# A layernorm fused into a large fp32 product: the first 20 tiles of the first column group rearranged

**Profiler page.** One profiled execution on the slowest core, in us unless ns is written; L12 is line 12 of the kernel. 1 busy time (PEld: TensorE's weight loads), 2 busy tenths in 40 slices (PEclk: granted clock), 3 DMA queues, 4 the chain that ended last, 5 costly groups with the idle time before them and its releaser, 6 DMA issues.

```text
span 790.8 us, 14894 instructions
## 1 busy us (share of the span) xinstructions
PE 783.2 (99%) x4728; PEld 689.9 (87%) x4728; DVE 762.0 (96%) x687; ACT 524.8 (66%) x858; POOL 557.9 (71%) x285
## 2 busy tenths in 40 slices
PE   9999999999999999999999999999999999999998
PEld 7888999999888888888888888888888888888886
DVE  7999989888999999999999999999999999999998
ACT  5899988886665556566576656655667655665562
POOL 4433333332386889999959669999996768999994
PEclk9999999999999999999999999999999999999999
DMA  9999999999999999999999999999999999999991
GB/s 354 388 404 412 385 358 348 334 342 345 329 348 336 356 374 361 354 365 365 363 340 343 336 333 402 356 363 353 360 370 335 342 343 350 398 368 360 352 345 54
DMA packets 51825, 277.27 MB, mean 351 GB/s; under 512 B 4368, under 2 KB 18448, under 8 KB 19024
## 3 DMA queue, kind: packets, MB, share of 16 engines
q1 hardware_dynamic: 51792, 276.84, 95.3%
HBM read 272.63 MB, written 4.19 MB: 350 GB/s over the span
## 4 chain that ended last, share of the span: by engine, by line
PE 85%; DVE 7%; issue 3%; DMA 3%; ACT 1%; SPq 0%; POOL 0%; DVEq 0%; ACTq 0%
PE sums L880 56%; PE sums L856 28%; DVE sums L649 3%; DMA adj_raw<-in_adj_dram 3%; DVE adj_lo L631 2%; DVE x_sb L673 1%; PE sums L922 1%; PE sums L937 0%; SPq L220 0%; DMA x_sb<-in_x_dram 0%; ACT adj_hi L378 0%; ACT h_all L363 0%; ACT h_all L346 0%; ACT h_fixed L383 0%; DVE stats L581 0%
## 5 line engine op out<-in xcount | busy, mean ns | idle before, releaser
L295 POOL TENSOR_TENSOR deg_pool<-deg_pool,adj_raw 128x512 f32<-128x512 f32 (+1 forms) x252 | 531.0, 2107 | 207.3 <-DVE adj_lo L631 120.4
L378 ACT ACTIVATE adj_hi<-adj_raw 128x1536 fp32r<-128x1536 f32 (+1 forms) x256 | 366.9, 1433 | 244.3 <-PE sums L880 233.4
L631 DVE TENSOR_TENSOR adj_lo<-adj_raw,adj_hi 128x1536 fp32r<-128x1536 f32 (+1 forms) x256 | 437.2, 1708 | 20.7 <-ACT adj_hi L378 18.6
L880 PE MATMUL sums<-adj_hi,h_fixed 128*128 128x512 f32 (+1 forms) x1536 | 411.3, 401 | 1.4 <-ACT h_fixed L383 1.3
L856 PEld LDWEIGHTS sums<-h_all,adj_raw 128*128 128x128 f32 x2304 | 291.9, 191 | 19.3 <-issue 0.8
L880 PEld LDWEIGHTS sums<-adj_hi,h_fixed 128*128 128x128 f32 x1536 | 265.5, 189 | 44.4 <-ACT h_fixed L383 1.3
L649 DVE TENSOR_TENSOR sums<-adj_raw,sums 128x1024 f32<-128x1024 f32 x248 | 302.2, 1219 | 0.1
L856 PE MATMUL sums<-h_all,adj_raw 128*128 (+1 forms) x2304 | 298.6, 275 | 0.5 <-DMA adj_raw<-in_adj_dram 0.3
L880 PE MATMUL sums<-adj_lo,h_fixed 128*128 128x512 f32 (+1 forms) x768 | 212.0, 383 | 0.3
L880 PEld LDWEIGHTS sums<-adj_lo,h_fixed 128*128 128x128 f32 x768 | 139.8, 188 | 30.3 <-DVE adj_lo L631 1.8
L383 ACT ACTIVATE h_fixed<-h_all 128x256 fp32r (+1 forms) x254 | 101.3, 402 | 0.0
(11 more groups left out here) (48 smaller groups left out, 104.7 us busy)
## 6 DMA issues: line engine op xcount, KB each, us to landing
adj_raw<-in_adj_dram SPq DMA_DIRECT2D x256, 1024.0 KB, 5.8
out_dram<-x_sb SPq DMA_DIRECT2D x3, 1024.0 KB, 8.6
x_sb<-in_x_dram SPq DMA_DIRECT2D x2, 768.0 KB, 9.7
x_sb<-in_x_dram SPq DMA_DIRECT2D x3, 384.0 KB, 12.6
out_dram<-x_sb SPq DMA_DIRECT2D x6, 128.0 KB, 1.9
x_sb<-in_x_dram SPq DMA_DIRECT2D x1, 256.0 KB, 2.8
out_dram<-x_sb SPq DMA_DIRECT2D x1, 256.0 KB, 2.4
x_sb<-in_x_dram SPq DMA_DIRECT2D x1, 0.5 KB, 9.5
```

The source lines that it names most:

```text
L295: nc.gpsimd.tensor_tensor(part, part, adj_cols, ALU.add).then_inc(pool_added, 1)
L378: nc.scalar.activation(adj_hi[:, s, 0:split_cols(g)], adj_raw[:, slot(g, i, k, RAW), 0:split_cols(g)], ACT.Copy).then_inc(hi_ready, 1)
L631: nc.vector.tensor_tensor(adj_lo[:, s, 0:cols], adj_raw[:, raw, 0:cols], adj_hi[:, s, 0:cols].bitcast(F32), ALU.subtract).then_inc(lo_read ...
L880: mm = nc.tensor.matmul(sums[:, SPLIT_BANK0 + b, 0:w], weights, moving[:, s, c:c + w], start=first and p == 0, stop=last and p == 2, skip_ ...
```

**Starting point.**

| what | value |
|---|---|
| time, median of 3 runs | 792.36 us (792.04 to 792.56) |
| the profiled execution: time, span | 792.61 us, 790.8 us |
| busy over the span: PE, VectorE (DVE), ScalarE (ACT), GpSimd (POOL) | 783.2, 762.0, 524.8, 557.9 us |
| granted TensorE clock | 0.999 of full |
| HBM read, mean rate over the span | 272.63 MB, 350 GB/s for reads and writes together |

**Reference program.**

```python
h = jnp.maximum(_layernorm(x, axis=-1), 0.0)     # x: 8192 x 128
msg = jnp.matmul(adj.T, h)                       # adj: 8192 x 8192, fp32
inv_deg = 1.0 / adj.sum(axis=0)
inv_deg = jnp.where(jnp.isinf(inv_deg), 0.0, inv_deg)
out = x + msg * inv_deg[:, None]
```

**Modification.** All of it acts in group 0, apart from the numbering of the slots, which is shifted by one from tile 7 on.

- Tile 6 lands in `scratch`, memory that later holds `split_sums` and `deg_seen`, and waits for no slot. Tiles 7 to 12 follow in the slots of tiles 0 to 5.
- `x` comes in 10 parts in place of 7, the first of 2 tiles; fewer tiles of `x` go out ahead of any tile of `adj`, and the part that holds tiles 28 to 33 goes out ahead of tile 13.
- Chunks 0 and 1 (tiles 4 to 15) are normalised in halves of three tiles, each with its own semaphores.
- ScalarE copies the degrees of tile 0 into PSUM in place of VectorE, and VectorE's additions of the following tiles move up in its order.
- For chunks 2 to 9 ScalarE writes the negated mean (a scale in the summing instruction) and the variance (one more instruction) itself; VectorE did each with an instruction of its own. `neg_mean` has room for all 64 tiles.
- In the iterations from 2 on, `fix_h` of the first tile comes right behind its `round_adj`, not behind that of the second tile, and ScalarE's instructions of iterations 2 to 7 are written out where there were loops.

Its core:

```diff
     HALF = HEAD // 2
-    x_parts = [0, HEAD] + [HEAD + RAW * n for n in (1, 2, 3, 5, 7, ITERS)]
-    stretches = [(2, 3), (3, 5), (5, ITERS - 2)]
-    x_stretches = [(2, 4), (4, ITERS)]
+    x_parts = [0, HALF, HEAD] + [HEAD + RAW * n for n in (1, 2, 3, 4, 5, 6, 8, ITERS)]
+    stretches = [(2, 3), (3, 4), (4, 6), (6, ITERS - 2)]
+    x_stretches = [(3, 5), (5, ITERS)]
...
+        scratch = sb("scratch", [P, GROUP_COLS])
+        split_sums = scratch[:, 0:MAX_COLS]
+        deg_seen = scratch[:, MAX_COLS:GROUP_COLS].rearrange("p (j c) -> p j c", c=P)
...
-        neg_mean = sb("neg_mean", [P, RAW])
+        neg_mean = sb("neg_mean", [P, TILES])
...
+        def raw_slot(g, i, k):
+            return slot(g, i, k, RAW) if ahead_of_extra(g, i, k) else (slot(g, i, k, RAW) - 1) % RAW
+        def raw_tile(g, i, k, c0, c1):
+            return scratch[:, c0:c1] if is_extra(g, i, k) else adj_raw[:, raw_slot(g, i, k), c0:c1]
...
-                    wait_back(sp, multiplied, g, i, k, RAW)
-                    wait_back(sp, deg_added, g, i, k, RAW)
-                    wait_back(sp, pool_added, g, i, k, RAW)
+                    if not ahead_of_extra(g, i, k) and not is_extra(g, i, k):
+                        first_round = g == 0 and isinstance(i, int) and tile_of(i, k) <= EXTRA + RAW
+                        back = RAW + 1 if first_round else RAW
+                        wait_back(sp, multiplied, g, i, k, back)
+                        wait_back(sp, deg_added, g, i, k, back)
+                        wait_back(sp, pool_added, g, i, k, back)
...
             load_x(0)
             reload(0, None, 0, 1)
             load_x(1)
-            reload(0, None, 1, HEAD)
+            reload(0, None, 1, 2)
             load_x(2)
+            reload(0, None, 2, HEAD)
             reload(0, 0, 0, 2)
             load_x(3)
-            reload(0, 0, 2, RAW)
+            reload(0, 0, 2, 3)
             load_x(4)
-            reload(0, 1, 0, RAW)
+            reload(0, 0, 3, RAW)
+            reload(0, 1, 0, 1)
+            load_x(5)
+            reload(0, 1, 1, 3)
+            load_x(6)
+            reload(0, 1, 3, RAW)
+            reload(0, 2, 0, 1)
+            load_x(7)
+            reload(0, 2, 1, RAW)
             for n, (i0, i1) in enumerate(x_stretches):
-                load_x(5 + n)
...
+            def half_scale(c, n):
+                places = half_places(n)
+                wait_half(pool, half_var_ready, var_chunks, c, n)
...
+                if c == 0:
+                    pool.wait_ge(relu_ready, 1)
+                else:
+                    wait_half(pool, half_relu_ready, relu_chunks, c - 1, n)
+                nc.gpsimd.tensor_tensor(rstd[:, places], var_eps[:, places], minus_half[:, places],
+                                        ALU.pow).then_inc(rstd_ready if n else half_rstd_ready, 1)
+                wait_half(pool, half_rstd_ready, rstd_chunks, c, n)
+                t0 = chunk_tiles(c)[0]
+                nc.gpsimd.tensor_tensor(shift[:, places], neg_mean[:, t0 + places.start:t0 + places.stop],
+                                        rstd[:, places],
+                                        ALU.mult).then_inc(shift_ready if n else half_shift_ready, 1)
...
+            head_rstd(0)
             add_degrees(0, None, 0)
-            chunk_scale(0)
-            for k in range(1, HEAD):
-                add_degrees(0, None, k)
-                if k == HEAD - 1:
-                    chunk_scale(1)
+            head_rstd(1)
+            add_degrees(0, None, 1)
+            half_scale(0, 0)
+            add_degrees(0, None, 2)
+            add_degrees(0, None, 3)
+            half_scale(0, 1)
+            add_degrees(0, 0, 0)
+            add_degrees(0, 0, 1)
+            add_degrees(0, 0, 2)
+            half_scale(1, 0)
+            add_degrees(0, 0, 3)
+            half_scale(1, 1)
+            add_degrees(0, 0, 4)
+            add_degrees(0, 0, 5)
             for k in range(RAW):
-                add_degrees(0, 0, k)
-            with pool.Fori(1, ITERS - 1) as i:
+                add_degrees(0, 1, k)
+                if k == 2:
+                    chunk_scale(2)
+            with pool.Fori(2, ITERS - 1) as i:
...
             def sum_rows(i, k0, k1):
                 t0 = chunk_tiles(i)[0]
                 for k in range(k0, k1):
                     last = nc.scalar.activation(h_all[:, t0 + k, 0:D], x_sb[:, t0 + k, :], ACT.Copy,
-                                                accum_out=row_sum[:, k:k + 1])
+                                                scale=-1.0 / D, accum_out=neg_mean[:, t0 + k:t0 + k + 1])
                 if k1 == RAW:
                     last.then_inc(sums_ready, 1)
             def sum_squares(i, k0, k1):
                 t0 = chunk_tiles(i)[0]
+                if k0 == 0:
+                    wait_scale(act, sums_ready, i - 2)
                 for k in range(k0, k1):
                     last = nc.scalar.activation(h_all[:, t0 + k, 0:D], x_sb[:, t0 + k, :], ACT.Square,
-                                                bias=neg_mean[:, k:k + 1],
+                                                bias=neg_mean[:, t0 + k:t0 + k + 1],
                                                 accum_out=square_sum[:, k:k + 1])
                 if k1 == RAW:
                     last.then_inc(squares_ready, 1)
+                    wait_scale(act, squares_ready, i - 2)
+                    nc.scalar.activation(var_eps[:, :], square_sum[:, :], ACT.Copy, scale=1.0 / D,
+                                         bias=EPS).then_inc(var_ready, 1)
...
                 for k in range(RAW):
-                    if k == 1:
+                    if k == 0:
                         wait_chunk(act, h_ready, i)
-                    if next_h and k == 3:
-                        wait_scale(act, shift_ready, i + 1)
-                    if next_h and k == 4:
-                        wait_chunk(act, relu_ready, i + 1)
-                    if later_h and k == 4:
-                        wait_scale(act, mean_ready, i)
-                    round_adj(0, i, k)
-                    if k == 1:
-                        fix_h(0, i, 0)
-                    if k > 0:
-                        fix_h(0, i, k)
+                    round_and_fix(0, i, k)
                     if later_h and k < 2:
                         sum_rows(i + 2, 3 * k, 3 * k + 3)
                     if next_h and k == 3:
+                        wait_scale(act, shift_ready, i + 1)
                         normalise(i + 1)
                     if next_h and k == 4:
+                        wait_chunk(act, relu_ready, i + 1)
                         round_h(i + 1)
                     if later_h and k >= 4:
                         sum_squares(i + 2, 3 * k - 12, 3 * k - 9)
+            def round_half(c, n):
+                t0, places = chunk_tiles(c)[0], half_places(n)
+                wait_half(act, half_relu_ready, relu_chunks, c, n)
+                nc.scalar.activation(h_rounded[:, places, :],
+                                     h_all[:, t0 + places.start:t0 + places.stop, 0:D],
+                                     ACT.Copy).then_inc(rounded_ready if n else half_rounded_ready, 1)
+            def normalise_half(c, n):
+                wait_half(act, half_shift_ready, shift_chunks, c, n)
+                normalise(c, half_places(n).start, half_places(n).stop)
+            def round_and_fix_half(c, k):
+                round_adj(0, c, k)
+                if k % (RAW // 2) == 0:
+                    wait_half(act, half_h_ready, h_chunks, c, k // (RAW // 2))
+                fix_h(0, c, k)
             def iteration_0():
                 for k in range(RAW):
-                    round_adj(0, 0, k)
-                    if k == 0:
-                        wait_chunk(act, h_ready, 0)
-                    fix_h(0, 0, k)
+                    round_and_fix_half(0, k)
                     if k == 1:
-                        act.wait_ge(x_landed[3], 16)
+                        normalise_half(0, 1)
+                        round_half(0, 1)
+                    if k == 2:
+                        act.wait_ge(x_landed[4], 16)
                         sum_rows(2, 0, RAW // 2)
+                    if k == 3:
+                        sum_rows(2, RAW // 2, RAW)
+                    if k == 4:
+                        normalise_half(1, 0)
+                        round_half(1, 0)
+                    if k == 5:
+                        normalise_half(1, 1)
+                        round_half(1, 1)
...
+            def iteration_1():
+                for k in range(RAW):
+                    round_and_fix_half(1, k)
+                    if k < 2:
+                        sum_squares(2, 3 * k, 3 * k + 3)
                     if k == 2:
-                        wait_scale(act, shift_ready, 1)
-                        normalise(1, 0, RAW // 2)
...
+                        act.wait_ge(x_landed[5], 16)
+                        sum_rows(3, 0, RAW)
...
+                    if k == 5:
```

(178 more changed lines are left out.)

55 lines of the change are left out of this document (12 added, 43 removed).

**Predicted.** TensorE was taken as the bound: 4.6 us of losses at the start of group 0 plus 0.3 us for the start, less 1.7 us for ScalarE, gave a 3.2 us gain and 789.2 us (787.8 to 790.9 in 8 cases of 10).

**After the run.** New time over old: 1.0013, so close to no change.

| | before | after |
|---|---|---|
| time, median of 16 runs | 792.34 us (792.04 to 793.37) | 793.32 us (792.97 to 794.66) |
| ratio of the times, 95% interval | | 1.0013 (1.0007 to 1.0019) |
| the profiled execution: time, span | 792.61, 790.8 us | 793.24, 791.0 us |
| span of the trace, median | 790.5 us (31 runs) | 791.1 us (16 runs) |
| time minus span | 1.73 to 1.85 us | 2.19 to 2.28 us |

The change makes the kernel slower by 0.98 us. The last two rows split this: about 0.6 us lie inside the span (the time from the first to the last recorded instruction), and about 0.45 us outside it. The second part is the same in every launch. The spans of the two profiled executions differ by only 0.2 us, so their traces show a part of the 0.6 us.

The account below looks back on a forecast made before the run.

Parts of the forecast that it names:

- 4.9 us are to be had: Start of group 0, tiles 0 to 17: at most 4.6 us of TensorE losses plus 0.3 us at the start can be gained.
- sooner start: Start of the kernel: the first part of `x` is 128 KB smaller, so the start may come 0.3 us sooner.
- what TensorE gains there moves the whole rest forward: Rest of the kernel after the start of group 0: TensorE stays the bound, so its gain carries through.
- The loads in smaller parts ahead of tile 16: Ahead of tile 16: 34 tiles of `x` go out in place of 46, 0.79 MB less, 2 us at 389 GB/s.
- The 1.13 us for `fix_h` should go: Tile 16: `fix_h` no longer stands behind the next rounding, so TensorE's wait of 1.13 us should go.
- I take off 1.7 us for ScalarE: Around tile 16: a TensorE 4 us ahead waits for the nearly full, further loaded ScalarE; 1.7 us off the gain.
- The other side: ScalarE falls some 3 us behind by added copy, variances and waits, eating the gain: 792.5 us; no chance of its own given.

**Why the prediction was wrong.**

It forecast 789.2 us, a gain of 3.2 us; the time is 793.32 us, against 792.34 before, ratio 1.0013 (1.0007 to 1.0019). The miss of 4.1 us has three parts: 1.7 us for the place of one step in GpSimd's order, some 2 us of gain that did not come even with that mended, and 0.45 us outside the span.

**The main cause of the loss inside the span:** the change put GpSimd's scale of chunk 2 (two short instructions that ScalarE needs to normalise the rows of tiles 16 to 21) behind its degree addition of tile 12, where it had stood behind that of tile 10. ScalarE stood still for 1.32 us waiting for it, then had no gap until it rounded tile 16, and TensorE waited 1.78 us there. With the scale one addition sooner, and nothing else touched, the changed kernel took 791.63 us, 1.7 us less, and was faster than the kernel before (0.9989, 0.9979 to 0.9998). The price of that one line is larger than the whole difference measured. The prediction has no term for it.

**"4.9 us are to be had" is the step that failed.** It took every tile slower than 3.08 us, 4.6 us in all up to tile 17, for time that TensorE could get back, plus 0.3 us for a sooner start. By TensorE's timeline before, 2.5 of the 4.6 us lie ahead of tile 9, 0.6 us between tiles 9 and 15, and 1.5 us at tile 16. The last two could be had: with the scale one addition sooner tile 15 began at 55.06 us, not 55.74, and the wait that made up most of the 1.5 us is gone. The rest could not:

- The losses ahead of tile 9 did not come back. In the changed kernel and in three variants of it (the scale sooner, the scale sooner with fewer squares, fewer warm-up products) TensorE began at 6.76 to 7.71 us and tile 9 at 36.42 to 36.74 us; in the kernel before these are 6.46 and 36.64 us. The waits point to the loads as what sets the pace here: ScalarE waited 6.7 us for loads of `adj` between 8 and 66 us, against 7.4 us before, and the DMA share was 1.00 to 1.09 in each 5 us from 5 to 30 us. No run changed the loads alone to show it.
- The sooner start did not come either. The smaller first load did land 0.72 us sooner (VectorE began on it at 2.88, not 3.60 us), but ScalarE then waited until 6.58 us for the first tile of `adj`. A start that TensorE's own warm-up holds up did not count: a copy of the kernel before with nine idle semaphores began at 7.45 us, not 6.46, and reached tile 17 at 63.33 us, not 63.38. Late loads are another matter: in one launch of the kernel before with ScalarE's loops written out, TensorE waited 1.37 us for the load of tile 0 and 1.64 us for that of tile 10, tile 17 began at 67.73 us, and the launch took 796.93 us.

**That what TensorE gains there moves the whole rest forward** held: with the scale one addition sooner tile 17 began 1.42 us before that of the kernel before, and the profiled span was 1.4 us shorter.

**The loads in smaller parts ahead of tile 16**, forecast to save 2 us of load time, worked as a mechanism: between the roundings of tile 7 and tile 16 ScalarE waits for no load, only for the scale, where before it waited 0.53, 0.91 and 0.31 us for loads. But load time saved is no gain for TensorE where something else comes last.

**"The 1.13 us for `fix_h` should go"**, that is TensorE's wait at tile 16 for ScalarE's rounded `h`, was right, and the 1.13 us went. TensorE needed the rounded `adj` of tile 16 first, though, and that came later still, so a wait of 1.78 us took its place.

**"I take off 1.7 us for ScalarE"**, because a TensorE 4 us ahead would wait for it around tile 16, had the right place and nearly the right size: tile 15 to 16 took 5.25 us, 2.2 more than a free tile. That the size came so near is luck, since the reason was wrong. TensorE was not 4 us ahead (at tile 15 it was 0.48 us ahead), and the added work was not most of it: with the scale one addition sooner tile 15 to 16 took 3.70 us, 0.6 more than a free tile, with all that work in place. Most of it was the wait for the scale, ready at 50.3 us where it had been 45.3. The variance that the scale needs was later too, at 44.2 us in place of 41.3, since the squares of chunk 2 went from iteration 0 to iteration 1; but it was there before the additions of tiles 11 and 12 began, so it was their place ahead of the scale that held it. The prediction weighed ScalarE's load and not the order on the engine that ScalarE waits for.

**The other side**, which the prediction told as ScalarE falling behind through the added copy and variances, with 792.5 us, had the place right again and the cause wrong: with the scale one addition sooner these added instructions are all still there, and the kernel is faster.

**Not in the prediction at all:** about 0.45 us outside the span (time minus span 2.19 to 2.28 us in place of 1.73 to 1.85), in every launch of the changed kernel and of the variants made from it. It is nearly half of the measured loss. Idle semaphores, used semaphores, three more loads, ScalarE's loops written out and a longer GpSimd program, each put alone into the kernel before, did not bring it. What does is open.

What remained with the scale mended: a median span of 789.4 us against 790.5, so 1.1 us of gain inside the span, of which 0.45 is lost outside it. When ScalarE also left out 1.9 us of work ahead of tile 16 the time was 791.45 us; these 0.2 us are too few to tell from noise, and the trace shows why no more came: ScalarE then waited 1.54 us for VectorE's low part of chunk 2.

**What to carry to other kernels.**

Slow tiles of a start-up phase are not a sum that can be claimed: find the tile at which executions with an early and a late start meet, and count only the losses behind it. When steps are put in another order, look up for each short step that another engine waits for what now stands ahead of it on its own engine; here one addition too many in front of two short instructions cost 1.7 us, more than the whole measured difference. And compare time minus span between two kernels before the whole difference is looked for in the trace.

**What the runs showed of the hardware.**

- TensorE's first matmuls are slow for a time that differs between executions, and the windows of the profile don't show it: the granted clock reads 1.00, the upper level of 2.4 GHz, in each 5 us from the start. In the kernel before, the 28 weight loads of the warm-up took 192 to 338 ns; in the changed kernel, in its profiled execution, none took less than 288 (min/median/max in the views by line, before and then after). With six warm-up products fewer the first tile took over the slowness: its first 12 records took 2.92 us, not 1.54. The Trainium skill, "TensorE: Matmul & The Clock Gate", section "Part 1: The HAM clock gate", says that the default state is throttled and that activity releases it, at a point that varies from run to run. The durations fit that, but no row here shows the throttle itself.

```profile
L964 PEld LDWEIGHTS sums<-identity x28: 192/276/338, 1.6 to 6.0; 128*128 128x128 f32 x28
```

```profile
L1050 PEld LDWEIGHTS sums<-identity x28: 288/333/338, 1.6 to 7.3; 128*128 128x128 f32 x28
```

- Time minus span is steady to 0.1 us for a kernel and differs between kernels (1.73 to 1.85 against 2.19 to 2.28 us).
